# Graph attention over 8 graphs: the adjacency mask loaded as bytes by source node instead of being turned on TensorE

**Profile.** How to read it: one execution, slowest core, us unless ns; L and a number is a source line. 1 busy time by engine, 2 the same in 40 slices (tenths; PEclk the granted TensorE clock), 3 DMA queues, 4 the chain that set the end, 5 groups by cost and what they waited for, 6 DMA issues and landing times.

```text
span 2078.0 us, 49359 instructions
## 1 busy us (share of the span) xinstructions
PE 1964.9 (95%) x16000; PEld 1882.2 (91%) x16000; DVE 1732.0 (83%) x2883; ACT 1387.1 (67%) x3313; POOL 649.8 (31%) x1164
## 2 busy tenths in 40 slices
PE   5799999999999999998999989999999999999997
PEld 3798999989999899998999989999899998999987
DVE  2677889878898788987889878898888977899997
ACT  4765757667576775767757686576866668566754
POOL 4340524415143240523406233051332414234000
PEclk9899999999999999999999999999999999999999
DMA  4736401173011830127210371114701156000100
GB/s 108 159 60 132 93 2 47 47 163 72 2 50 45 175 61 17 41 56 172 47 32 27 68 173 32 33 32 83 170 16 38 37 100 155 2 22 11 42 21 31
DMA packets 76893, 138.89 MB, mean 67 GB/s; under 512 B 5952, under 2 KB 55872, under 8 KB 76608
## 3 DMA queue, kind: packets, MB, share of 16 engines
q0 software_dynamic: 18432, 67.12, 18.7%
q1 hardware_dynamic: 58176, 68.30, 10.3%
HBM read 185.60 MB, written 16.91 MB: 97 GB/s over the span
## 4 chain that ended last, share of the span: by engine, by line
PE 73%; DVE 9%; DMA 9%; issue 6%; ACT 2%; POOL 2%; DVEq 0%; SPq 0%; POOLq 0%; ACTq 0%
PE acc L819 19%; PE acc L821 18%; PE acc L820 18%; PE ps_w L781 10%; DMA adj_in<-in_adj 8%; PE ps_a L757 5%; DVE g_lo L420 4%; DVE g_full L405 3%; PE ps_h L769 2%; POOL rstd L371 1%; ACT g_hi L662 1%; DMA x_in<-in_x 1%; PE acc L781 0%; PE ps_h L802 0%; POOL vareps L369 0%
## 5 line engine op out<-in xcount | busy, mean ns | idle before, releaser
L819 PE MATMUL acc<-v_hi,g_hi 128*128 128x258 f32 x4096 | 1223.4, 299 | 36.1 <-DVE g_lo L420 23.1
L821 PE MATMUL acc<-v_hi,g_lo 128*128 128x258 f32 x4096 | 1165.1, 284 | 0.0
L820 PE MATMUL acc<-v_lo,g_hi 128*128 128x258 f32 x4096 | 1163.3, 284 | 0.0
L662 ACT ACTIVATE g_hi<-g_full 128x1024 fp32r<-128x1024 f32 x512 | 542.1, 1059 | 538.5 <-PE acc L821 484.6
L819 PEld LDWEIGHTS acc<-v_hi,g_hi 128*128 128x128 f32 x4096 | 782.3, 191 | 52.4 <-DVE g_lo L420 30.2
L420 DVE TENSOR_TENSOR g_lo<-g_full,g_hi 128x1024 fp32r<-128x1024 f32 x512 | 625.5, 1222 | 195.7 <-ACT g_hi L662 188.4
L820 PEld LDWEIGHTS acc<-v_lo,g_hi 128*128 128x128 f32 x4096 | 783.1, 191 | 2.2
L405 DVE SCALAR_TENSOR_TENSOR g_full<-beta_b,r_col,adj_t 128x512 f32<-128x512 f32 x1024 | 738.4, 743 | 51.8 <-DMA beta_b<-beta_rows 15.6
L821 PEld LDWEIGHTS acc<-v_hi,g_lo 128*128 128x128 f32 x4096 | 780.5, 191 | 0.0
L369 POOL TENSOR_TENSOR vareps<-moment,eps 128x1 f32<-128x1 f32 x256 | 126.4, 494 | 774.8 <-DVE moment L438 773.0
L781 PE MATMUL ps_w<-wcat,hcol 128*128 128x258 f32 x960 | 250.4, 383 | 0.0
(11 more groups left out here) (65 smaller groups left out, 1382.6 us busy)
## 6 DMA issues: line engine op xcount, KB each, us to landing
adj_in<-in_adj POOLq DMA_DIRECT2D x128, 512.0 KB, 5.3
x_in<-in_x SPq DMA_DIRECT2D x128, 128.0 KB, 2.1
xres<-in_x SPq DMA_DIRECT2D x32, 512.0 KB, 6.2
out_x<-xres SPq DMA_DIRECT2D x32, 512.0 KB, 3.4
beta_b<-beta_rows SPq DMA_DIRECT2D x16, 768.0 KB, 5.1
beta_b<-beta_rows SPq DMA_DIRECT2D x16, 256.0 KB, 4.5
wcat<-in_L_gnn_W SPq DMA_DIRECT2D x2, 256.0 KB, 8.3
g_full<-in_L_gnn_a SPq DMA_DIRECT2D x2, 256.0 KB, 8.6
```

The source lines that it names most:

```text
L662: nc.scalar.activation(g_hi[:, s % GS, :, :], g_full[:, s % GS, :, :], ACT.Copy).then_inc(g_hi_made, 1)
L819: nc.tensor.matmul(acc[t][:, 0:FW], hi, v_hi[:, kt, :], start=(kt == 0), stop=False)
L820: nc.tensor.matmul(acc[t][:, 0:FW], hi, v_lo[:, kt, :], start=False, stop=False)
L821: ins = nc.tensor.matmul(acc[t][:, 0:FW], lo, v_hi[:, kt, :], start=False, stop=(kt == T - 1))
```

**Old kernel.**

| | before |
|---|---|
| median of three runs | 2078.99 us |
| span of the profiled execution | 2078.0 us |
| TensorE (PE) busy | 1964.9 us, 95% |
| VectorE (DVE) busy | 1732.0 us, 83% |
| ScalarE (ACT) busy | 1387.1 us, 67% |
| GpSimd (POOL) busy | 649.8 us, 31% |
| VectorE idle for x tiles, first 100 us | 33.4 us |
| copies of one graph's turned mask start | 672.4 to 749.4 us |

**Task.**

```python
# x: (8, 2048, 256) f32, adj: (8, 2048, 2048) int32, W: (256, 256), a: (512)
def attention(h, adj, W, a):
    Wh = einsum('bni,io->bno', h, W)
    e = leaky_relu((Wh @ a[:256])[:, :, None] + (Wh @ a[256:])[:, None, :], 0.2)
    return einsum('bnm,bmo->bno', softmax(where(adj > 0, e, -big), axis=2), Wh)

h = maximum(layernorm(x), 0);  x = x + attention(h, adj, W0, a0)
h = maximum(layernorm(x), 0);  x = x + elu(attention(h, adj, W1, a1))
```

**Patch.** The adjacency is handed to the kernel in the order graph, chunk of targets, source within its tile, source tile, target within the chunk. One casting DMA per chunk (int32 to byte) writes 16 x 512 bytes to each partition of the mask, and the mask keeps its two halves for two graphs. The load of a chunk for the next graph of the same half is issued once the layer 1 phase has read that chunk; those of graphs 0 and 1 are issued in the prologue. The turning matmuls, ScalarE's copies, the bf16 tiles, the scaled identity and two banks of PSUM go.

```diff
+    FREED_AT = {min(NQ * c + NQ, STEPS - 1): c for c in range(NC)}
-        adj_t = sb("adj_t", [P, 2, NQ, N], U16)
-        adj_in = sb("adj_in", [P, NS, N], BF16)
+        adj_t = sb("adj_t", [P, 2, NC, T, CH], U8)
...
             # gpsimd
-            def adj_load(graph, t):
-                j = 16 * graph + t
-                wait(pool, adj_turned, 2 * (j - NS) + 2)
-                pool.dma_start(adj_in[:, t % NS, :], adj_rows[graph, t, :, :]).then_inc(adj_loaded[t % NS], 16)
+            def adj_load(graph, parity, c):
+                pool.dma_start(adj_t[:, parity, c, :, :], adj[graph, c, :, :, :]).then_inc(adj_loaded[c], 16)
...
             def phase(ph):
                 for s in range(STEPS):
-                    for graph, t in adj_jobs(ph, s):
-                        adj_load(graph, t)
                     if ph.next is not None and s in TILE_AT:
                         tile_rstd(ph.next.p, TILE_AT[s])
+                    if ph.adj_after is not None and s in FREED_AT:
+                        c = FREED_AT[s]
+                        pool.wait_ge(g_made, COLS * ph.p + T * c + T)
+                        adj_load(ph.adj_after, ph.parity, c)

             for t in range(T):
                 tile_rstd(0, t)
-                if t % 4 == 3 and t // 4 + NS < TC:
-                    adj_load(0, t // 4 + NS)
+                if t % 4 == 3 and t // 4 + 1 < NC:
+                    adj_load(0, 0, t // 4 + 1)
+            for c in range(NC):
+                pool.wait_ge(adj_loaded[c], 16)
+                adj_load(1, 1, c)
...
             # vector: edge_weights
-                    dve.wait_ge(adj_kept, 32 * ph.graph + 8 * c + 8)
+                    dve.wait_ge(adj_loaded[c], 16 * (ph.graph + 1))
...
-                byte = adj_t[:, ph.parity, m, CH * c:CH * c + CH].bitcast(U8)[:, i:2 * CH:2]
                 nc.vector.scalar_tensor_tensor(
                     out=g_full[:, m % GS, i, :], in0=beta_b[:, CH * c:CH * c + CH],
-                    scalar=r_col[:, ph.odd, kt:kt + 1], in1=byte, op0=ALU.max, op1=ALU.mult).then_inc(g_made, 1)
+                    scalar=r_col[:, ph.odd, kt:kt + 1], in1=adj_t[:, ph.parity, c, kt, :], op0=ALU.max, op1=ALU.mult).then_inc(g_made, 1)
...
             # scalar: adj_keep and its calls go; tensor: adj_turn and its calls go
-                for m in range(NQ // 2):
-                    for i in range(2):
-                        kt = NQ * h + 2 * m + i
-                        ins = nc.tensor.matmul(ps_a[h][:, m, :], adj_in[:, t % NS, P * kt:P * kt + P],
-                                               ident_b[:, i, :], start=(i == 0), stop=(i == 1))
-                ins.then_inc(adj_turned, 1)
...
             # host
+        if name == "adj":
+            b, n = a.shape[:2]
+            a = np.ascontiguousarray(a.reshape(b, n // 512, 512, n // 128, 128).transpose(0, 1, 4, 3, 2))
```

More of the change, by code:

```diff
@@ L24 @@
 F32R = mybir.dt.float32r
-BF16 = mybir.dt.bfloat16
 U8 = mybir.dt.uint8
-U16 = mybir.dt.uint16
 ACT = mybir.ActivationFunctionType
@@ L42, in __init__ @@
         self.prev = self.next = None
-        self.late_adj = None
-        self.early_adj = None
+        self.adj_after = None
         self.first = isinstance(p, int) and p == 0
@@ L61, in gat_kernel @@
     GS = 2
-    NS = 2
     TILE_AT = {1 + (6 * t) // 5: t for t in range(T)}
@@ L70, in gat_kernel @@
     SPREAD_AT = EXP_AT + 1
+    FREED_AT = {min(NQ * c + NQ, STEPS - 1): c for c in range(NC)}
     HIGH_AT = STEPS - NQ + 4
     REST_AT = HIGH_AT + 2
[L75 to L79, removed]
     assert 3 * NQ <= SPREAD_AT < STEPS and EXP_AT <= HIGH_AT
     scratch = nc.dram_tensor("beta_rows", (T, P), F32).ap()
-    adj_rows = adj.rearrange("b (t p) j -> b t p j", p=P)
     x_rows = x.rearrange("b (t p) f -> b p t f", p=P)
@@ L114, in gat_kernel @@
         ident_f = sb("ident_f", [P, P])
-        ident_b = sb("ident_b", [P, 2, P], BF16)
         ones = sb("ones", [P, P])
@@ L146, in gat_kernel @@
         ps_w = pb("ps_w", [P, 512])
-        ps_a = [pb(f"ps_a{h}", [P, NQ // 2, P]) for h in range(2)]
         lead_h = [acc[t][:, :].rearrange("p (k i) -> p k i", k=K2) for t in range(2)]
@@ L158, in gat_kernel @@
         x_loaded = [sem(f"x_loaded{i}") for i in range(XS)]
-        adj_loaded = [sem(f"adj_loaded{i}") for i in range(NS)]
+        adj_loaded = [sem(f"adj_loaded{c}") for c in range(NC)]
         res_loaded = [sem(f"res_loaded{c}") for c in range(NC)]
         out_stored = [sem(f"out_stored{c}") for c in range(NC)]
-        adj_turned = sem("adj_turned")
-        adj_kept = sem("adj_kept")
         stats_made = sem("stats_made")
@@ L217, in opening @@
             a.next, b.prev, b.next, c.prev = b, a, c, b
-            a.late_adj = 1
-            b.early_adj = 1
             return [a, b]
@@ L226, in middle @@
             b.next = make(2 * r + 2, 0, 1, r)
-            a.late_adj, b.early_adj = r + 1, r + 1
+            a.adj_after = r + 1
             return [a, b]
@@ L244, in program @@
                 phase(ph)
[L246 to L255, removed]
         def before(ph, c):
@@ L343, in _ @@
         def _(pool):
-            def adj_load(graph, t):
-                j = 16 * graph + t
-                wait(pool, adj_turned, 2 * (j - NS) + 2)
-                pool.dma_start(adj_in[:, t % NS, :], adj_rows[graph, t, :, :]).then_inc(adj_loaded[t % NS], 16)
-            adj_load(0, 0)
-            adj_load(0, 1)
+            def adj_load(graph, parity, c):
+                pool.dma_start(adj_t[:, parity, c, :, :], adj[graph, c, :, :, :]).then_inc(adj_loaded[c], 16)
+            adj_load(0, 0, 0)
             nc.gpsimd.memset(ones[:], 1.0)
@@ L359, in _ @@
             pool.wait_ge(consts_made, 2)
-            nc.gpsimd.tensor_copy(ident_b[:, 0, :], ident_f[:]).then_inc(consts_made, 1)
-            nc.gpsimd.tensor_scalar(ident_b[:, 1, :], ident_f[:], 256.0, None, ALU.mult).then_inc(consts_made, 1)
-            pool.wait_ge(consts_made, 4)
             def tile_rstd(n, t):
@@ L590, in _ @@
         def _(act):
[L591 to L597, removed]
             def tile_normalise(ph, t):
@@ L700, in phase @@
                     edge_high_ahead(ph, s)
-                    for graph, t in adj_jobs(ph, s - 1):
-                        adj_keep(graph, t, (1,))
                     if ph.next is not None:
@@ L720, in phase @@
                             values_high(ph.next.p, s - HIGH_AT)
-                    for graph, t in adj_jobs(ph, s):
-                        adj_keep(graph, t, (0,))
             first = opening()[0]
@@ L731, in _ @@
                     tile_keep(first, t - 2, 1)
-                if t % 4 == 1 and t < T:
-                    adj_keep(0, t // 4)
             factors(first)
@@ L830, in phase @@
                         attend(ph, s, i)
-                        for graph, t in adj_jobs(ph, s):
-                            adj_turn(graph, t, i)
                     if ph.next is not None and s - 2 in TILE_AT:
@@ L843, in phase @@
                             spread(ph.next)
-            pe.wait_ge(consts_made, 4)
+            pe.wait_ge(consts_made, 2)
             first = opening()[0]
@@ L853, in _ @@
                     tile_project(first, t - 1, 1)
-                if t % 4 == 1 and t < T:
-                    adj_turn(0, t // 4, 0)
-                    adj_turn(0, t // 4, 1)
             pe.wait_ge(wcat_made, 8)
```

**After the run.** Change in run time: -2.2%.

The kernel after the change takes 2033.62 us (median of four runs, 2032.59 to 2034.74) against 2078.89 us before on the same chip: a ratio of 0.9782, interval 0.9766 to 0.9799. It is faster by 45 us, and I had forecast 1914 us; the time lies well above my range.

A forecast was written before the change was run, and what follows sets the result against it. TensorE was taken to set the pace in steady stretches, VectorE next. From 2079 us, 188 us for the removed turns came off and 23 us of DMA contention went on: 1914 us, range 1880 to 1955.

The forecast's parts named there:

- the strongest rival: Casting transfer of 32 KB rows runs several times slower, every phase waits for the mask chunk: about 2,200 us; slower 0.04.
- the removal: Turning matmuls leave TensorE's queue: 188 us gained, 168 over seven graphs and some 20 for graph 0; at most 202.
- 15 us for the opening: Opening: graph 0's and graph 1's loads come in bursts beside awaited x tiles and the beta rows, charged 15 us.
- 8 us for x tiles held up later: After the opening: x tiles held up by the mask loads, which come in bursts, charged 8 us.
- the 23 us for contention of the DMA: Mask loads, one transfer per chunk, contend with x tiles and beta rows on the DMA engines: 23 us added.
- the queue for graph 1: Opening: graph 1's loads come in bursts with graph 0's, beside x tiles and beta rows; within the 15 us charged.
- the nine turning steps at the end of a phase: Nine of a graph's 16 turning steps, ending a phase, should run at the free 3.0 us each.
- seven steps of the next phase at 3.7 us: Seven turning steps opening the next phase, where VectorE is busy for 18.88 of 20 us: 3.7 us each expected.
- ScalarE's copies: The copies on ScalarE go with the turns, but are off the path; no gain priced for them.
- the casting rate: Mask loads take 389 us on all 16 engines, 12.2 us for each 4 MB of source, if the rate stays.

**Why the prediction was wrong.**

The direction was right: the turning work and its waits left TensorE's path, and the strongest rival (a casting transfer several times slower) did not come. The time was wrong: 2033.6 us in place of 1914, 120 us off, from two terms. The new loads cost 113.8 us in place of 23, which is 91 us of the miss, and the removal gave 159 us in place of 188, which is the other 29.

**The loads cost 113.8 us, and this is the main cause of the outcome.** With the removal kept and all mask loads left out, the kernel took 1924.0 us, with a span of 1918.2 against 2032.0 us. I had charged 15 us for the opening and 8 us for x tiles held up later. The first is 41.4 us over the kernel before (110.4 against 69.0 us to the first low part `g_lo`, with which the first phase begins), and 59.6 us over the kernel without loads. The second is 52.0 us: five layer 1 phases lose 10 us each when the load of chunk 0 is issued just ahead of an x tile. With the loads of the first two chunks issued at steps 17 and 20 of such a phase in place of 8 and 16, behind its last x tile, those phases took exactly the time of before and the kernel 1983.6 us.

**The step that failed: the 23 us for contention of the DMA.** I had seen that a chunk fills the 16 engines for some 12 us (measured: eight rows of 1.3 us on each engine, 14.1 us to landing) and that x tiles are waited for beside it, but I put down 15 and 8 us without working out how long a small transfer is held. An x tile that takes 2 us alone is eight rows of 1 KB on each engine, one row starts for each mask row, and so it lasts as long as the whole burst: 13.9 us. VectorE waits for the tile in order, ahead of mask passes that TensorE needs. A sign of it stood in the kernel before: with loads whose rows hold 8 KB of source, VectorE waited 33.4 us for x tiles in the opening, against 14.8 us with neither loads nor turns. With rows of 8 KB in place of 32 KB, the same bytes and the same issue points, the five phases lost 1.6 us in all in place of 52.0, and the kernel took 1976.1 us.

The Trainium skill, page "DMA: Bandwidth & Descriptors", section "Issuing engines are not separate DMA queues", says that transfers started by GpSimd and by SyncE run on the same 16 DMA engines and interleave. The traces agree: while a chunk was loaded, x rows and mask rows started in turn. The section "Queues, rings and completion order" of the same page says that an engine takes turns between queues by packets, typically of 9 to 17 descriptors. The turns measured here are shorter than that, and the measurement decides: one x row started for each mask row (110 beside 111 in one burst), so each x row waits for one long row.

**In the opening I under-priced the queue for graph 1.** Its four loads, issued within 2.2 us late in the opening, stood beside the 8 KB store of the beta rows (9.6 us to land, 1.4 before) and their load (15.2 us, 4.5 before). With these loads moved into the first two phases the first low part came 19.3 us earlier and the kernel took 2010.8 us. The other 40.3 us are, by difference, graph 0's loads beside the x tiles.

**The removal was mis-sized, by about 29 us.** I priced it at 188 us, 24 us for each of seven graphs and 20 for graph 0; without any loads the kernel is 159 us faster (2082.7 - 1924.0), some 18 us for each of the seven and some 31 for graph 0. The 31 hold 18.2 us of the opening, in which the loads of the kernel before went too. I took the nine turning steps at the end of a phase to fall to 3.0 us each, the pace of the fastest stretch of the trace. The last ten steps of such a phase now take 35.5 us, 3.55 each, and VectorE is busy for 32.78 of 35 us in them: the preparation of the next phase's values stands there, and it had been hidden while the turns stretched the same steps to 46 us. The other half, seven steps of the next phase at 3.7 us, came close (30.8 to 31.1 us for its first eight steps, 3.9 each). I had checked the next engine for the one stretch and not for the other.

**What held:** the mask pass stayed at 743 ns, ScalarE's copies were as good as off the path (all of ScalarE is 2% of the chain that ended last before the change; no run took the copies away alone), and the casting rate did not fall (337 us of the 16 engines in place of 389 us, for the same source).

**What to carry to other kernels.**

A long transfer beside short ones is to be judged by the length of its rows and by when it is issued, not by its share of the engines: what matters is which small transfer on the path is issued while it runs. Split its rows, or issue it where nothing small is waited for; here either of the two alone was worth 50 to 58 us, more than the change itself had brought; the two together did not run. And when work is taken off the busiest engine, price each stretch by the second engine's busy time in that very stretch, not by the fastest stretch of the trace.

**What was not expected of the hardware.**

- Two queues shared a DMA engine one row for one row, for rows of 1 KB (50 ns) against rows of 32 KB of source (1.3 us): 110 x rows and 111 mask rows started in the nine us from 608 to 616. With mask rows of 0.34 us it was the same: 86 beside 85 in two us.
- Whether a transfer gets ahead of such a burst is decided by a fraction of a us. Issued 0.17 us after the burst's own issue an x tile landed in 2.3 us; in the five phases in which it was issued 0.33 to 0.36 us after it, in 13.4 to 14.4 us.
- Behind queued bursts SyncE's own issuing slows down. Its four residual loads, which wait for nothing, took 2.2 us to issue before the change and 24.1 us after it, one of them 15.6 us; with graph 1's loads moved away they took 2.2 us again. The four issues after the change, with their duration (min, median, max ns) and their landing:

```profile
L249 SPq DMA_DIRECT2D xres<-in_x x4: 433/3996/15577, 93.0 to 109.7; - x4
...
DMA to landing us min/median/max: 15.4/28.1/29.5
```

What holds the issue, no run here tells.
